# A conv-attention block with its layer norm and first products in halves, and the first image's values with v stationary

## The diff under test

It has six parts.

1. `wqk @ x` is made in two halves of 128 pixels, four heads each, in eight banks. Its copies into `qk` are halved too. The patches of the first half start when the first half's copies are there. The five `keep_busy` products behind `wqk @ x` go; one is put ahead of the shifted taps, and the fifth unit of patches moves ahead of the turned taps.
2. Of the block copies of each softmax half, ScalarE takes head 1 of the first half before its second exponentials; the waits of the window weights and their order around the second turned probabilities are changed to suit.
3. The layer norm runs in two halves of 128 tokens, each in banks of its own. ScalarE squares the first half and VectorE, from a copy in SBUF, the second. The query products start with the first half. Four `keep_busy` products around it become one.
4. For image 0 the products with v have v as the stationary operand (32 columns per head, padded with zeros) and the exponentials as the moving one. The result is copied to SBUF and transposed on TensorE.
5. The norm of image 0 ahead of the router moves from GpSimd to ScalarE, with a shift that VectorE makes after its work on the tokens of image 1.
6. In the tail the order of the products changes: the biases of the second layer come earlier, the router row of image 1 comes ahead of its hidden layer.

```diff
+        cent = sb("cent", [128, HALF])
+        cent_ready = sem("cent_ready")
...
-        v1 = sb("v1", [128, 2, BH, HD + 1])
+        v1 = sb("v1", [128, 2, BH, LANE])
+        ov = sb("ov", [128, P])
...
+        nshift = sb("nshift", [128, 2])
...
-        QK_BANK = (1, 2, 3, 4)
-        G_BANK = (5, 6, 1, 2, 3, 4, 5, 6)
+        QK_BANK = ((1, 2, 3, 4), (0, 7, 6, 5))
+        G_BANK = (1, 2, 3, 4, 5, 6, 1, 2)
...
-        center_ps, var_ps = bank[0], bank[1]
+        center_ps, var_ps = (bank[0], bank[1]), (bank[4], bank[3])
...
+        ov_ps = bank[6][:, 0:P]
...
+        def qk_copy_aps(half, h, b):
             rows = slice(C * b, C * b + C)
-            return qk[rows, :, b, h], bank[QK_BANK[h]][rows, 0:P]
+            return qk[rows, HALF * half:HALF * half + HALF, b, h], bank[QK_BANK[half][h]][rows, 0:HALF]
...
+            pool.memset(v1[:, :, :, HD + 1:LANE], 0.0)
...
-            pool.wait_ge(t2_ready, 1)
-            pool.wait_ge(trstd_ready, 1)
-            for s in range(2):
-                last = pool.tensor_scalar(xn2t[:, s, 0, :], t2[:, s, 0:C], tmv[:, 0, s, 0:1], trstd[:, 0, s:s + 1],
-                                          ALU.subtract, ALU.mult)
-            last.then_inc(xn2t_pool, 1)
...
-                pool.wait_ge(*((xn2t_pool, 1), (xn2t_dve, 1))[b])
+                pool.wait_ge(*((xn2t_act, 1), (xn2t_dve, 1))[b])
...
-            for h in range(HEADS):
-                mm(bank[QK_BANK[h]][:, 0:P], wqk[:, h, :], x[:, :], start=True, stop=True).then_inc(qk_done, 1)
-                if h == 0:
-                    pe.wait_ge(mid_loaded, 16)
-                    pe.wait_ge(xsum_ready, 1)
-                    mm(dir_ps[:, 0:BH * STRIPS * 2], xsum[:, 0:1].to_broadcast([128, 128]), field("mid", "dir_w"), start=True,
-                       stop=True).then_inc(dir_done, 1)
+            for half in range(2):
+                for h in range(HEADS):
+                    if (half, h) == (1, HEADS - 1):
+                        pe.wait_ge(dirs_ready, 1)
+                    mm(bank[QK_BANK[half][h]][:, 0:HALF], wqk[:, h, :], x[:, HALF * half:HALF * half + HALF], start=True,
+                       stop=True).then_inc(qk_done, 1)
+                    if (half, h) == (0, 0):
+                        pe.wait_ge(mid_loaded, 16)
+                        pe.wait_ge(xsum_ready, 1)
+                        mm(dir_ps[:, 0:BH * STRIPS * 2], xsum[:, 0:1].to_broadcast([128, 128]), field("mid", "dir_w"), start=True,
+                           stop=True).then_inc(dir_done, 1)
...
-            keep_busy(5, bank[0])
...
             pe.wait_ge(qk_act, HEADS)
             pe.wait_ge(qk_dve, HEADS)
-            pe.wait_ge(dirs_ready, 1)
             patches(0)
             patches(1)
             patches(2)
             patches(3)
+            pe.wait_ge(qk_act, 2 * HEADS)
+            pe.wait_ge(qk_dve, 2 * HEADS)
             patches(4)
+            patches(5)
             turned_taps()
-            patches(5)
+            keep_busy(1, bank[7])
             pe.wait_ge(tapst_ready, 1)
             shifted_taps(0)
             patches(6)
...
-                pe.wait_ge(prblk_dve, 2 * half + 2)
-                pe.wait_ge(prblk_act, 2 * half + 2)
+                pe.wait_ge(prblk_dve, (1, 3)[half])
+                pe.wait_ge(prblk_act, (3, 5)[half])
...
             turned_probabilities(0)
             keep_busy(3, bank[4])
             window_weights(0)
-            window_weights(1)
             turned_probabilities(1)
-            for s in range(2, PLACES):
+            for s in range(1, PLACES):
                 window_weights(s)
...
             pe.wait_ge(xb_ready, 1)
-            mm(center_ps[:, 0:P], field("l0", "center"), xb[:, :], start=True, stop=False)
+            for s in range(2):
...
             pe.wait_ge(oc_ready, 2)
             pe.wait_ge(cwo_s_ready, 1)
-            mm(center_ps[:, 0:P], wo_s[:, 0, :], oc[:, :], start=False, stop=True).then_inc(center_done, 1)
-            keep_busy(1, bank[4])
-            pe.wait_ge(sq_ready, 1)
-            mm(var_ps[:, 0:P], field("l0", "channel_mean"), sq[:, :], start=True, stop=True).then_inc(var_done, 1)
+            for s in range(2):
+                mm(center_ps[s][:, 0:HALF], wo_s[:, 0, :], oc[:, HALF * s:HALF * s + HALF], start=False, stop=True).then_inc(center_done, 1)
+            pe.wait_ge(sq_act, 1)
+            mm(var_ps[0][:, 0:HALF], field("l0", "channel_mean"), sq[:, 0:HALF], start=True, stop=True).then_inc(var_done, 1)
+            pe.wait_ge(sq_dve, 1)
+            mm(var_ps[1][:, 0:HALF], field("l0", "channel_mean"), sq[:, HALF:P], start=True, stop=True).then_inc(var_done, 1)
             pe.wait_ge(wo_s_ready, 1)
             for s in range(2):
                 last = mm(t1_ps[s][:, 0:128], oc[:, 128 * s:128 * s + 128], wo_s[:, 1, :], start=False, stop=True)
             last.then_inc(t1_done, 1)
-            keep_busy(3, bank[4])
+            keep_busy(1, bank[6])
             pe.wait_ge(l1_loaded, 16)
-            pe.wait_ge(xn_ready, 1)
-            for b, rows in enumerate(HALVES):
-                mm(q1_ps[b][:, 0:P], field("l1", "wq")[rows, :], xn[rows, :], start=True, stop=True).then_inc(q1_done, 1)
+            for s in range(2):
+                pe.wait_ge(xn_ready, s + 1)
+                for b, rows in enumerate(HALVES):
+                    last = mm(q1_ps[b][:, HALF * s:HALF * s + HALF], field("l1", "wq")[rows, :], xn[rows, HALF * s:HALF * s + HALF],
+                              start=True, stop=True)
+                    if s == 1:
+                        last.then_inc(q1_done, 1)
             for b, rows in enumerate(HALVES):
                 mm(k1_ps[b][:, 0:P], field("l1", "wk")[rows, :], xn[rows, :], start=True, stop=True).then_inc(k1_done, 1)
             for tc in range(2):
...
                             last.then_inc(st_done, 1)
-            def values(b, h):
-                pe.wait_ge(pe1_ready, HEADS * b + h + 1)
+            def values_in_lanes():
+                pe.wait_ge(pe1_ready, HEADS)
+                for tc in range(2):
+                    for h in range(HEADS):
+                        last = mm(ov_ps[QUARTERS[h], :], v1[:, tc, h, :], pe1[:, h, tc, :], start=(tc == 0), stop=(tc == 1))
+                last.then_inc(ov_done, 1)
+            def turned_values():
+                pe.wait_ge(ov_ready, 1)
+                for s in range(2):
+                    last = pe.transpose(o1_ps[0][:, 128 * s:128 * s + 128], ov[:, 128 * s:128 * s + 128], eye[:, :])
+                last.then_inc(o1_done, 1)
+            def values(h):
+                pe.wait_ge(pe1_ready, HEADS + h + 1)
                 for s in range(2):
                     at = (2 * h + s) * (HD + 1)
                     for tc in range(2):
                         for j, part in enumerate(HALVES):
-                            last = mm(o1_ps[b][part, at:at + HD + 1], pe1[:, HEADS * b + h, tc, 128 * s + 64 * j:128 * s + 64 * j + 64],
-                                      v1[:, tc, HEADS * b + h, :], start=(tc == 0), stop=(tc == 1))
+                            last = mm(o1_ps[1][part, at:at + HD + 1], pe1[:, HEADS + h, tc, 128 * s + 64 * j:128 * s + 64 * j + 64],
+                                      v1[:, tc, HEADS + h, 0:HD + 1], start=(tc == 0), stop=(tc == 1))
                 if h == HEADS - 1:
                     last.then_inc(o1_done, 1)
             def normed(b):
...
                     for rows in HALVES:
                         last = mm(xn2_ps[b][rows, 128 * s:128 * s + 128], xn2t[:, s, b, :], eye[:, :], start=True, stop=True)
...
...
             pe.wait_ge(max_ready, HEADS + 2)
             keep_busy(1, qm_ps[1])
             maxima_turned(1)
-            values(0, 0)
-            values(0, 1)
+            keep_busy(1, bank[3])
+            pe.wait_ge(pe1_ready, 2)
             shifted_scores(1)
-            values(0, 2)
-            values(0, 3)
-            values(1, 0)
-            values(1, 1)
-            values(1, 2)
-            values(1, 3)
-            keep_busy(3, bank[2])
+            values_in_lanes()
+            values(0)
+            turned_values()
+            values(1)
+            values(2)
+            values(3)
+            pe.wait_ge(ffn_loaded, 16)
+            second_bias(0)
+            keep_busy(2, bank[2])
             normed(0)
+            keep_busy(1, bank[2])
             router_row(0)
             normed(1)
             hidden(0)
+            second_bias(1)
+            router_row(1)
             hidden(1)
-            router_row(1)
-            second_bias(0)
-            second_bias(1)
...
-            def qk_copy(h):
-                act.wait_ge(qk_done, h + 1)
-                act.activation(*qk_copy_aps(h, 1), ACT.Copy).then_inc(qk_act, 1)
...
-            qk_copy(0)
-            qk_copy(1)
+            for h in range(HEADS):
+                qk_copy(0, h)
             act.wait_ge(norm2_ready, 1)
             act.activation(lnorm2[:, :], norm2[:, :], ACT.Ln).then_inc(lnorm_ready, 1)
```

(105 more changed lines are left out.)

3 lines of the change are left out of this document (2 added, 1 removed).

## The program it belongs to

```python
# x: [2, 64, 16, 16]
x = conv_attention(x)           # Q, K, V = W @ x; for each pixel and head, softmax over 32 keys
                                # sampled bilinearly along 4 directions (from the mean of x);
                                # group norm per head, Wo, + bo, + x
t = to_tokens(x)                # [2, 256, 64]
n = layernorm(t)
q, k, v = n @ Wq.T + bq, n @ Wk.T + bk, n @ Wv.T + bv      # 4 heads of 16
t = t + softmax(q @ k.T / 4) @ v                            # 256 x 256 scores per head
n = layernorm(t)
w = n @ wr + br                 # router: the 127 highest tokens of each image are processed
y = gelu(n @ w1 + b1) @ w2 + b2
t = t + n + where(selected, w * y, 0)
```

## Where the time went without the edit

| what | value |
|---|---|
| time, median of 3 runs (lowest to highest) | 62.4 us (62.3 to 63.17) |
| the profiled execution's own time / its span | 62.12 us / 60.3 us |
| granted TensorE clock, mean | 1.0 of full speed |
| PE matmul busy | 51.3 us, 85% of the span |
| DVE / ACT / POOL busy | 34.4 us / 26.2 us / 7.1 us |
| chain that ended last, by engine | PE 63%, DVE 13%, ACT 12%, issue 5%, POOL 2% |
| `keep_busy` products (L386), busy | 10.6 us of PE's 51.3 us |

### One profiled run, no edit

The page is one execution under the profiler, slowest core; times in us unless marked ns, Lnnn a source line. Parts: engine busy times, 40 slices in busy tenths (PEclk is TensorE's granted clock), DMA queues, the critical chain, the costliest instruction groups (busy, mean ns, idle before and its releaser), DMA issues.

```text
span 60.3 us, 1918 instructions
## 1 busy us (share of the span) xinstructions
PE 51.3 (85%) x811; PEld 36.7 (61%) x816; DVE 34.4 (57%) x103; ACT 26.2 (43%) x61; POOL 7.1 (12%) x22
## 2 busy tenths in 40 slices
PE   4999978999978398989997786999889999499930
PEld 1345828987844097989956263665548799064920
DVE  1904696763659958322246505519994026999760
ACT  2602895844250736572011244330038496089600
POOL 6897000000000000000000000000000000751000
DMA  0879993575342626502700000000000000000002
GB/s 0 241 201 362 392 416 142 172 201 163 139 137 58 208 96 182 155 11 41 281 16 0 0 0 0 5 5 0 0 0 11 0 0 11 0 0 0 0 4 83
DMA packets 2752, 5.63 MB, mean 93 GB/s; under 512 B 312, under 2 KB 888, under 8 KB 2744
## 3 DMA queue, kind: packets, MB, share of 16 engines
q1 hardware_dynamic: 2168, 4.27, 22.2%
q10 hardware_dynamic: 576, 1.25, 6.0%
HBM read 5.39 MB, written 0.13 MB: 91 GB/s over the span
## 4 chain that ended last, share of the span: by engine, by line
PE 63%; DVE 13%; ACT 12%; issue 5%; POOL 2%; DVEq 0%; POOLq 0%; ACTq 0%
PE psum L386 8%; PE psum L422 7%; PE psum L523 7%; PE psum L494 5%; ACT qk L716 4%; PE psum L608 4%; PE psum L585 4%; PE psum L438 4%; PE psum L619 3%; PE psum L643 2%; PE psum L535 2%; POOL xn2t L369 2%; PE psum L653 2%; PE psum L395 2%; PE psum L598 2%
## 5 line engine op out<-in xcount | busy, mean ns | idle before, releaser
L386 PE MATMUL psum<-idle_bf 128*128 128x512 bf16 (+1 forms) x33 | 10.6, 423 | 1.5 <-POOL idle_bf L348 0.9
L386 PEld LDWEIGHTS psum<-idle_bf 128*128 128x128 bf16 x38 | 3.6, 106 | 5.2 <-issue 2.3
L369 POOL TENSOR_SCALAR xn2t<-t,tmv,trstd 128x64 f32<-128x64 f32 x2 | 1.1, 585 | 45.8 <-ACT trstd L821 45.8
L1000 DVE TENSOR_REDUCE spread<-psum 128x2 f32<-128x512 f32 x8 | 4.9, 685 | 1.4 <-PE psum L585 1.4
L494 PE MATMUL psum<-prblk,taps_t 128*120 128x128 f32 x32 | 4.1, 278 | 1.2 <-ACT prblk L761 1.1
L422 PE MATMUL psum<-qk,xw 128*64 128x64 f32 (+1 forms) x128 | 4.6, 223 | 0.6 <-ACT qk L716 0.6
L814 ACT ACTIVATE pe<-psum 128x512 f32<-128x512 f32 x8 | 4.1, 603 | 2.0 <-PE psum L608 2.0
L422 PEld LDWEIGHTS psum<-qk,xw 128*64 128x64 f32 (+1 forms) x128 | 4.0, 134 | 1.5 <-ACT qk L716 1.1
L494 PEld LDWEIGHTS psum<-prblk,taps_t 128*120 128x120 f32 x32 | 3.7, 183 | 1.9 <-DVE prblk L937 1.9
L619 PEld LDWEIGHTS psum<-v,pe 128*64 128x64 f32 x128 | 3.9, 138 | 0.5 <-issue 0.3
L523 PE MATMUL psum<-wf,xwt 120*64 120x32 f32 x128 | 3.9, 223 | 0.2 <-issue 0.2
(11 more groups left out here) (143 smaller groups left out, 91.0 us busy)
## 6 DMA issues: line engine op xcount, KB each, us to landing
xwt<-x_turned SPq DMA_DIRECT2D x8, 240.0 KB, 2.9
xw<-x_windows SPq DMA_DIRECT2D x2, 480.0 KB, 7.8
xw<-x_windows ACTq DMA_DIRECT2D x2, 480.0 KB, 7.8
pack_ffn<-pack_ffn_dram SPq DMA_DIRECT2D x1, 481.5 KB, 3.5
pack_l<-pack_l_dram SPq DMA_DIRECT2D x1, 322.0 KB, 9.1
pack_l<-pack_l_dram SPq DMA_DIRECT2D x1, 257.0 KB, 2.9
pack_mid<-pack_mid_dram ACTq DMA_DIRECT2D x1, 135.5 KB, 2.6
x<-x_dram ACTq DMA_DIRECT2D x1, 128.0 KB, 2.3
```

The lines of the kernel that those rows point to most:

```text
L369: last = pool.tensor_scalar(xn2t[:, s, 0, :], t2[:, s, 0:C], tmv[:, 0, s, 0:1], trstd[:, 0, s:s + 1], ALU.subtract, ALU.mult)
L386: mm(free[:, 0:width], idle_bf[:, :].to_broadcast([128, 128]), idle_bf[:, :].to_broadcast([128, width]), start=True, stop=True)
L1000: dve.tensor_reduce(spread[:, b, :, h, HD], bank[S1_BANK[b][h]][:, :].rearrange("p (s t) -> p s t", s=2), AX.X, ALU.max).then_inc(max_read ...
```

## On the chip

The edit cost 1.8% of the run time.

| comparison | the changed kernel, median (range), runs | the kernel before, median (range), runs | ratio, 95% interval |
|---|---|---|---|
| first | 62.98 us (62.92 to 63.82), 4 | 62.35 us (61.79 to 63.17), 4 | 1.0176 [1.0119, 1.0233] |
| second | 62.51 us (61.40 to 65.22), 12 | 62.72 us (61.79 to 65.17), 23 | 0.9961 [0.9893, 1.0028] |
| third | 62.76 us (61.80 to 63.62), 12 | 63.07 us (61.62 to 64.01), 24 | 1.0011 [0.9949, 1.0073] |

The first comparison is the one that the forecast was made for: 1.8% slower by the ratio, 1.0% by the medians. The two larger ones, made later with the same kernels, do not bear it out: both intervals hold 1. The first rests on very few executions, and single executions of either kernel differ by 2 us and more, so the ratios leave out the slowest executions of each kernel.

What follows compares the result with a forecast made beforehand. Bound by dependent steps, each waiting for one engine, not PE's throughput; gains 0.3 + 0 + 0.85 + 0 + 0.3 = 1.45 us, from 62.4 to about 61.0 us, range 60.2 to 62.1.

Steps and rivals of the forecast that it cites:

- Start: First products to shifted taps: halved copies let patches begin near 8.4 us, not 9.3; most is lost again, shifted taps gain 0.3 us.
- Softmax: Softmax stage: block copies come about as early as before and PE bounds the eight window weights; gain 0.
- Layer norm: Square to query products: two halves overlap, half the query products done before the last half norm; gain 0.85 us.
- Values of image 0: Image 0's products with v: about 1 us less PE work, but exponentials, copy and transposes (0.9 us) hold it; gain 0.
- the forecast's rival: Lane products of image 0 do not overlap in column groups: 4.8 us, ending near 63.8 us; over 2% slower given 0.06.
- Norm of image 0: Norm before the router: GpSimd's 1.15 us becomes about 0.5 us on ScalarE; less the shift's wait, with earlier router row, 0.3 us.

## Afterwards

### Why the prediction was wrong

The forecast was 61.0 us, from a sum of gains of 1.45 us; measured were 62.98 us against 62.35 us, and in two larger comparisons 0.4% less and 0.1% more than the kernel before. On the whole the change gives nothing that these runs can tell from zero, and the main cause is that its one real gain is paid back: the layer norm in halves takes 0.58 us less, and the stretch from the keys to the last result 0.62 us more. There the new products of image 0 with v make image 0 ready for its norm 0.6 us later. Putting back the moving v for image 0 gave 0.22 us, putting the norm back on GpSimd after it a further 0.31 us, and 0.09 us are left for the order of the last products and all else. The start, where the first products in halves bring the patches forward by 0.46 us, does not bring the shifted taps forward at all: in three traces they came 0.18, 0.49 and 1.08 us later than in the kernel before. With the turned taps, the values and the norm put back, the kernel took 61.78 us, 0.9836 [0.9771, 0.9901] of the kernel before.

- **Start, forecast 0.3 us gained; this step failed.** It let the patches wait for their copies alone, the first half until about 8.4 us and the second until about 10.6 us. Both waited for the windows of x instead. The first half's copies were done at 8.04 us, but the first part of the windows landed at 8.76 us and the patches began at 8.89 us. The second half went on at 11.0 to 11.6 us in four traces with this start, each time 0.13 or 0.14 us behind the landing of the third part; in a kernel whose second half reads the early windows instead, it followed without a gap, and the shifted taps came 0.27 to 0.58 us sooner. And the step took the move of patches(5) ahead of the turned taps for harmless: with the turned taps back between patches(4) and patches(5), the stretch from patches(4) to the shifted taps went from 1.90 to 1.53 us. It also expected the taps to be held up by the new copies; they were ready 0.7 us earlier, and nothing could use that. Before the change the third part had landed 0.5 us ahead of its first use, and no row showed a wait for the windows, so they looked free.
- **Softmax, forecast 0; right.** From the first shifted taps to the first product of the averages: 13.33 us in both traces.
- **Layer norm, forecast 0.85 us gained; right in kind, but the gain was a third smaller.** It gave 0.58 us (4.11 to 3.53 us), alone as well as with the rest. The term took the two halves as two streams side by side. The second half's square needs a copy and a product on VectorE, 0.29 us each, so it is ready 0.56 us behind ScalarE's, and the second variance began 0.56 us behind the first.
- **Values of image 0, forecast 0; they cost at least 0.22 us, and this step failed.** The price of the products was right: the sixteen wide passes took 1.07 us. One after another they would have taken 4.8 us by the forecast's rival, and still some 3.4 us by the 0.22 us at which passes of 256 columns followed each other in `wqk @ x` before the change (an estimate); so the column groups do overlap, and the rival fell. The Trainium skill says of this in "TensorE: Matmul & The Clock Gate", Part 3: Packing small matmuls, that several products run at once in different tiles of the array; the trace agrees, with 1.07 us for sixteen passes of 256 columns. What was missed is what the narrow products did: half of them (1.11 us) ran while VectorE made the shifted queries of image 1, when PE has nothing else. They were free, and their replacement comes behind that wait with a copy (0.42 us) and transposes of its own; image 0 was ready 0.6 us later.
- **Norm of image 0, forecast 0.3 us gained; it gained nothing, and this step failed.** Two ScalarE instructions took 0.77 us, not 0.5. The Trainium skill gives for one, in "ScalarE: Activation LUTs", What ACT_TABLE_LOAD costs, about 280 ns fixed with a bias from memory, 93 ns more for a second such operand and 0.83 ns per element; an estimate from that page is 0.43 us for 64 elements, and two that overlap by 93 ns come to 0.76 us, which the trace bears out with 0.77 us. The rest is the wait: the shift is made on VectorE behind the tokens of image 1, while on GpSimd the norm began 0.2 us behind its scale. With the values of image 0 already put back, the scale was there at 51.04 us and the norm on ScalarE began at 51.91 us; putting it back on GpSimd as well then gave 0.31 us. In the changed kernel itself the scale came late, at 52.20 us, and the norm ended 1.29 us behind it, against 1.33 us on GpSimd. So there the norm costs nothing by itself, and the late values carry nearly all of the 0.62 us; that is an estimate from these rows, as no run put the norm back alone.

What sets the first comparison apart from the later ones is shown only in part. Of the 0.8 us between the first two traces 0.25 us lie between the shifted taps and the centering. There the kernel before took 21.32 us, and the changed kernel 21.57, 21.85 and 21.31 us in its three traces; the excess is a pause of TensorE in the averages that came in three of ten traces. The start varies by as much: TensorE reached its full clock at 6.29 us in the second trace of the changed kernel and at 10.19 us in the third, where the first products ended so late that there was no wait for the windows at all. How these fell in the first four executions of each kernel stays open, as one of each was profiled; the comparison with twelve and that with twelve more say that the 1.8% is not a property of the change.

### What to carry to other kernels

A product that fills a wait is free, however badly it uses the engine; before replacing it by a cheaper one, see what stood idle around it and whether the new one can stand in the same place. When work is brought forward, look at what it reads next: a transfer that landed just in time shows as no wait in the profile before and sets the pace after, so read its landing time. And an instruction that one engine makes for another, as the shift here, has to stand where its inputs are ready, not at the end of a block of other work. When two parts lie on one path, what each costs depends on the order in which they are undone. Where single executions scatter by 3% and more, four runs each do not settle a question of 1%: compare fixed stretches of the traces, and repeat the comparison.

### What the runs showed of the hardware

The same first products take very different times in different executions. From the timelines of PE, 3.5 to 10.2 us, of the first profiled execution of the changed kernel and then of its third:

```profile
3.61 1.22 PE L397 MATMUL psum<-pack_qk 64*128 64x256 f32 x2
...
6.08 1.78 PE L407 MATMUL psum<-x,wqk 128*128 128x128 f32 x14
```

```profile
3.62 1.22 PE L397 MATMUL psum<-pack_qk 64*128 64x256 f32 x2
...
6.77 3.30 PE L407 MATMUL psum<-x,wqk 128*128 128x128 f32 x14
```

The busy times of PE by stretch in that third execution, with the granted clock in the last column but two:

```profile
6.80:9.40 2.60, 2.60 (x13) 2.60 (x13) 1.94 (x9) 2.06 (x7) 0.00 (x0) 1.00 0.98 394
```

The 1.00 is no measurement. The trace's first record of the clock stands at 10.19 us, with the full clock, and the view prints 1.00 where there is none. Up to 9.65 us the fourteen products began 0.21 us apart, against 0.11 us in the first execution; of the passes behind them the first two, at 10.00 us, took 0.33 and 0.34 us, and those from 10.2 us on 0.22 us. In the execution of the kernel with three parts put back the first record stands at 8.96 us, inside these same products. From its busy times by stretch, for the instructions on `wqk` (a product that spans the cut counts twice):

```profile
6.85:8.88 2.03, 2.03 (x10) 2.03 (x10) 0.00 (x0) 0.00 (x0) 0.00 (x0) 1.00 1.00 396
8.88:9.57 0.69, 0.69 (x6) 0.57 (x5) 0.00 (x0) 0.00 (x0) 0.00 (x0) 1.00 0.61 242
```

So by the spacing TensorE runs the start at half its clock, 1.2 GHz in place of 2.4 GHz, and the moment of the rise differs by execution: the first record stands at 3.58, 5.51, 5.62, 6.29, 8.96 and 10.19 us in six traces, while the first `keep_busy` product began at 0.89 us in all of them. Four traces have no record of the clock. In one of these, of the kernel with the layer norm alone, the product of `pack_qk` took 0.70 us instead of the 1.13 us of the kernel before, and everything behind it began 0.48 us earlier, though the code is the same up to there. The Trainium skill says in "TensorE: Matmul & The Clock Gate", What's actually happening, that the array starts at 1.2 GHz and goes to 2.4 GHz once it has been busy, at a point that differs from run to run; the traces agree, with that point anywhere between 3.58 and 10.19 us.

The clock can also fall late in the kernel. From the busy times by stretch of the kernel with the turned taps ahead of patches(5), the execution that took 64.22 us:

```profile
52.40:53.30 0.90, 0.00 (x0) 0.00 (x0) 0.60 (x5) 0.74 (x3) 0.00 (x0) 1.00 0.00 0
53.30:56.70 3.40, 3.31 (x21) 2.12 (x23) 1.68 (x7) 2.09 (x5) 0.98 (x2) 0.50 0.00 0
56.70:60.00 3.30, 3.21 (x44) 2.10 (x44) 2.74 (x13) 1.68 (x4) 0.00 (x0) 1.00 0.00 0
```

PE had been idle for 1.04 us, waiting for the norm of image 0, and from the keys to the last result it took 22.27 us instead of 20.82 us. The same idle time stands in the second trace of the changed kernel, whose records have the full clock from 6.29 us to 60.9 us, and the products behind it took 0.66 us there instead of 1.12 us; so the idle time is not enough by itself. One such stretch takes the mean clock of an execution to 0.973. A mean of 0.972 or 0.973 occurs in executions of both kernels, 63.82 us in the first comparison, 65.17 and 65.22 us in the second; that these had such a stretch too is likely, but they were not profiled.

PE also paused for 0.27 us in the middle of the averages without anything that the profile shows as awaited. From the timeline of the changed kernel in the second comparison, 29.3 to 30.9 us:

```profile
30.23 0.54 PE L528 MATMUL psum<-wf,xwt 120*64 120x32 f32 x10 [0.27 <-issue]
```

In three traces the products behind this place came late, by 0.54 us in this one, 0.27 us in the first of the changed kernel and 0.23 us in that with the turned taps ahead of patches(5); in the other seven they did not. In all ten a transfer of 16 KB of instructions began 0.97 to 1.13 us behind the first of the averages. It took 1.44, 1.40 and 1.12 us in those three and 0.91 to 1.00 us in the other seven. That PE waited for it is not shown.
